# Last stage: layer norm of y from deviations that TensorE makes, in halves, with the z planes moved

**Profile.** One profiled execution on the slowest core, in us unless ns is written; L12 is line 12 of the kernel. 1 busy time (PEld: TensorE's weight loads), 2 busy tenths in 40 slices (PEclk: granted clock), 3 DMA queues, 4 the chain that ended last, 5 costly groups with the idle time before them and its releaser, 6 DMA issues.

```text
span 5406.7 us, 52241 instructions
## 1 busy us (share of the span) xinstructions
PE 3745.3 (69%) x12552; PEld 1788.9 (33%) x12552; DVE 4373.8 (81%) x3829; ACT 3599.4 (67%) x4552; POOL 3816.0 (71%) x2252
## 2 busy tenths in 40 slices
PE   7766666668776666666877666666678766666677
PEld 4322222224532222222453222222245322222224
DVE  4499999984549999998454999999845499999974
ACT  4478888852448888885245788888524578888852
POOL 2199999980219999998022999999802299999970
PEclk8889999999789999999988899999987899999998
DMA  0122222210012222221001222222100122222210
GB/s 24 40 73 74 78 79 72 79 53 9 8 40 73 76 76 79 73 76 53 9 8 45 72 79 73 79 76 77 47 11 6 46 74 79 73 76 79 74 47 7
DMA packets 120206, 307.41 MB, mean 57 GB/s; under 512 B 24196, under 2 KB 24196, under 8 KB 118756
## 3 DMA queue, kind: packets, MB, share of 16 engines
q1 hardware_dynamic: 119428, 300.24, 18.2%
q10 hardware_dynamic: 448, 3.54, 0.2%
HBM read 290.70 MB, written 5.90 MB: 55 GB/s over the span
## 4 chain that ended last, share of the span: by engine, by line
issue 29%; PE 26%; DVE 21%; ACT 19%; POOL 3%; ACTq 1%; DVEq 1%; DMA 0%; POOLq 0%; SPq 0%
PE psum L761 15%; DVE work L1229 10%; DVE psum L1215 6%; ACT work L681 5%; ACT work L667 5%; PE psum L951 2%; ACT L667 2%; POOL work L469 2%; ACT small L679 2%; PE psum L824 2%; PE psum L933 1%; POOL work L484 1%; PE psum L808 1%; ACT work L599 1%; PE psum L916 1%
## 5 line engine op out<-in xcount | busy, mean ns | idle before, releaser
L469 POOL TENSOR_TENSOR work<-work 128x768 f32<-128x768 f32 x1152 | 2078.3, 1822 | 49.1 <-ACT work L681 49.1
L951 PE MATMUL psum<-work,packed_weights 128*128 128x512 f32 (+1 forms) x4608 | 1787.8, 513 | 92.1 <-DVE work L1200 46.9
L933 PE MATMUL psum<-b_c_split_rows,state_selectors 96*128 96x512 bf16 x3168 | 815.3, 343 | 1273.4 <-DVE work L1229 1133.4
L484 POOL TENSOR_TENSOR work<-work,c_rows_spread 128x768 f32<-128x768 f32 x720 | 1317.5, 1830 | 174.8 <-DVE work L1229 174.8
L667 ACT ACTIVATE work<-work,neg_a 128x768 f32<-128x768 f32 x1152 | 1012.6, 927 | 641.6 <-PE psum L951 639.7
L1229 DVE TENSOR_TENSOR_SCAN work<-work,small,psum 128x768 f32<-128x768 f32 x768 | 1389.2, 1809 | 42.3
L681 ACT ACTIVATE work<-work,small,neg_a 128x768 f32<-128x768 f32 x1152 | 1147.6, 1023 | 24.2
L1215 DVE TENSOR_TENSOR psum<-work,psum 128x768 f32<-128x768 f32 x1152 | 1084.2, 941 | 64.5 <-POOL work L469 61.4
L951 PEld LDWEIGHTS psum<-work,packed_weights 128*128 128x128 f32 x4608 | 826.7, 200 | 856.6 <-issue 731.0
L933 PEld LDWEIGHTS psum<-b_c_split_rows,state_selectors 96*128 96x128 bf16 x3168 | 200.2, 99 | 1865.6 <-DVE work L1229 1583.4
L1229 DVE TENSOR_TENSOR_SCAN work<-work,psum 128x768 f32<-128x768 f32 x384 | 671.5, 1749 | 7.7 <-ACT work L667 1.9
(11 more groups left out here) (144 smaller groups left out, 3487.3 us busy)
## 6 DMA issues: line engine op xcount, KB each, us to landing
c_rows_spread<-c_rows SPq DMA_DIRECT2D x1440, 192.0 KB, 3.3
b_c_split_rows<-work SPq DMA_DIRECT2D x48, 144.0 KB, 3.6
scan_input<-in_x SPq DMA_DIRECT2D x4, 864.0 KB, 6.7
out<-work ACTq DMA_DIRECT2D x4, 864.0 KB, 4.8
c_rows<-dt_and_c_rows SPq DMA_DIRECT2D x4, 576.0 KB, 5.0
work<-in_xpw SPq DMA_DIRECT2D x4, 258.0 KB, 2.6
packed_weights<-in_pack SPq DMA_DIRECT2D x1, 979.5 KB
b_c_split_rows<-in_masks SPq DMA_DIRECT2D x4, 236.2 KB
```

What stands on the lines that cost most here:

```text
L469: nc.gpsimd.tensor_tensor(ring(G, t), ring(G, t), u(UX[r % 2], PC), ALU.mult)\
L484: nc.gpsimd.tensor_tensor(ring(A, t), ring(G, t), CR[:, k * PC:(k + 1) * PC], ALU.mult)\
L933: last = mm(PS[:, bank + c0 // 512, 0:cw], spread, PBC[:, 2 * which + s, at + c0:at + c0 + cw], start=True, stop=True)
L951: last = mm(PS[:, Y_BANK + c0 // 512, 0:cw], ident, ring(A, t)[:, c0:c0 + cw], start=(n == 0), stop=(n == NSTATE - 1), skip_group_check=True)
```

**Old kernel.**

| what | us |
|---|---|
| median of three runs | 5407.66 |
| the profiled execution's own time | 5408.54 |
| its span in the trace | 5406.7 |
| DVE busy in the span | 4373.8 (81%) |
| POOL busy | 3816.0 (71%) |
| PE busy | 3745.3 (69%) |
| ACT busy | 3599.4 (67%) |
| one table load on ACT, mean | 1.283 |

**Computes.**

```python
y1 = y[:, 0]
y2 = y[:, 1, :, ::-1]
y3 = swapaxes(y[:, 2].reshape(Bs, E, Ws, Hs), 2, 3).reshape(Bs, E, L)
y4 = swapaxes(y[:, 3, :, ::-1].reshape(Bs, E, Ws, Hs), 2, 3).reshape(Bs, E, L)
ys = (y1 + y2 + y3 + y4).reshape(Bs, E, Hs, Ws)      # E = 192 channels, L = 2304 positions
yn = moveaxis(ys, 1, -1)
mu = yn.mean(-1, keepdims=True)
var = yn.var(-1, keepdims=True)
yn = (yn - mu) / sqrt(var + 1e-05) * ln_g + ln_b
u = moveaxis(yn, -1, 1) * z                          # z: half of the input projection
t = relu(bn(conv2d(u, c1_w, c1_b)))                  # 1 x 1, 192 -> 384
t = relu(bn(conv2d(t, c2_w, c2_b, groups=2 * E, pad=1)))   # 3 x 3, one filter a channel
t = conv2d(t, c3_w, c3_b)                            # 1 x 1, 384 -> 96, then squeeze and excite
```

**Modification.** The y runs sum in place: a forward run of the turned group g = 1 is added to the turned piece of the sum so far, a reversed run goes back to it turned, and the Ds constants come in with the g = 0 and g = 2 runs. For g = 2 a reversed run is two operations, of 64 rows each, into `RD`: the lower half straight, the upper half turned. So y's planes are no longer joined by PE; PE multiplies with "identity minus 1/192" and "-1/192" and gets deviations from the mean directly. Planes are done in halves of three banks with a signal each. The z input is written before the last y run, the z planes of the first 128 channels come ahead of the deviations and are copied out of PSUM by ACT, and those of the other 64 follow the variance. Ln and Exp, the scaling and the gating go by halves, and the first convolution starts on a half. The weight pack grows by 320 columns.

```diff
...
+        ZG, ZA = XS[1], XS[2]
...
-                sp.wait_ge(ys_psum.sem, ys_psum.at(b))
+                sp.wait_ge(dev_psum.sem, dev_psum.at(b))
...
-                alone(pool, (ys_psum, ys_psum.at(b, 1)), (carried, carried.at(b)))
+                alone(pool, (y_out, y_out.at(b)), (carried, carried.at(b)))
...
-                act.wait_ge(y_out.sem, y_out.at(b))
-                act.wait_ge(carried.sem, carried.at(b))
-                act.wait_ge(ys_psum.sem, ys_psum.at(b, 1))
-                f(chunked(u(YA)), ps6(128), ACT.Identity, bias=small(DSUM, 128)).then_inc(ys_sb.sem, 1)
-                act.wait_ge(ys_psum.sem, ys_psum.at(b, 2))
-                f(chunked(u(YB, L, 64)), ps6(64), ACT.Identity, bias=small(DSUM + 1, 64)).then_inc(ys_sb.sem, 1)
-                act.wait_ge(yd_ready.sem, yd_ready.at(b, 1))
-                f(u(SA), u(YA), ACT.Square).then_inc(ysq_ready.sem, 1)
-                act.wait_ge(yd_ready.sem, yd_ready.at(b, 2))
-                f(u(SBQ, L, 64), u(YB, L, 64), ACT.Square).then_inc(ysq_ready.sem, 1)
-                act.wait_ge(yvar_psum.sem, yvar_psum.at(b))
-                inverse_root(u(SD), ps6(128), small(EPS5, 128), yvar_ln, yinv)
+                for h in range(2):
+                    act.wait_ge(z_psum.sem, z_psum.at(b, h + 1))
+                    f(chunked(ZA[:, half(h)]), PS[:, 2 + 3 * h:5 + 3 * h, 0:CH], ACT.Copy).then_inc(za_sb.sem, 1)
+                for k, (src, at, rows) in enumerate(((YA, SA, 128), (YB, SBQ, 64))):
+                    for h in range(2):
+                        act.wait_ge(yd_ready.sem, yd_ready.at(b, 2 * k + h + 1))
+                        f(u(at, L, rows)[:, half(h)], u(src, L, rows)[:, half(h)], ACT.Square).then_inc(ysq_ready.sem, 1)
+                for h in range(2):
+                    act.wait_ge(yvar_psum.sem, yvar_psum.at(b, h + 1))
+                    f(chunked(u(SD)[:, half(h)]), ps3(128, h), ACT.Ln, bias=small(EPS5, 128)).then_inc(yvar_ln.sem, 1)
+                for h in range(2):
+                    act.wait_ge(yvar_ln.sem, yvar_ln.at(b, h + 1))
+                    f(u(SD)[:, half(h)], u(SD)[:, half(h)], ACT.Exp, scale=-0.5).then_inc(yinv.sem, 1)
...
+                def half_plane(lhs_rhs, rows, bank, h, done):
+                    for c in range(3 * h, 3 * h + 3):
+                        for k, (lhs, rhs) in enumerate(lhs_rhs):
+                            last = mm(PS[0:rows, bank + c % 3, 0:CH], lhs, rhs(c), start=(k == 0),
+                                      stop=(k == len(lhs_rhs) - 1))
+                    last.then_inc(done.sem, 1)
+                pe.wait_ge(zg_ready.sem, zg_ready.at(b))
+                for h in range(2):
+                    half_plane([(w("z_a", C), cut(ZG[0:C, :]))], 128, 2 + 3 * h, h, z_psum)
                 pe.wait_ge(y_out.sem, y_out.at(b))
-                plane([(ident, cut(XS[0][:, :])), (ident, turned(XS[1][:, :]))], 128, ys_psum)
-                pe.wait_ge(ys_sb.sem, ys_sb.at(b, 1))
-                plane([(ident[:, 0:64], cut(XS[2][:, :])), (ident[:, 64:128], turned(XS[2][:, :]))], 64, ys_psum)
-                pe.wait_ge(ys_sb.sem, ys_sb.at(b, 2))
+                pe.wait_ge(y_low.sem, y_low.at(b))
+                for h in range(2):
+                    pe.wait_ge(za_sb.sem, za_sb.at(b, h + 1))
+                    half_plane([(w("dev_a"), cut(XS[0])), (w("minus_mean"), cut(RD))], 128, 3 * h, h, dev_psum)
+                for h in range(2):
+                    pe.wait_ge(yd_ready.sem, yd_ready.at(b, h + 1))
+                    half_plane([(w("dev_b"), cut(RD)), (w("minus_mean")[:, 0:64], cut(XS[0]))], 64, 3 * h, h, dev_psum)
                 pe.wait_ge(low_zero.sem, low_zero.at(b))
-                plane([(w("mean192"), cut(u(YA))), (w("mean192"), cut(u(YB)))], 128, ymu_psum)
-                pe.wait_ge(yd_ready.sem, yd_ready.at(b))
-                pe.wait_ge(ysq_ready.sem, ysq_ready.at(b))
-                plane([(w("mean192"), cut(u(SA))), (w("mean192"), cut(u(SBQ)))], 128, yvar_psum)
-                pe.wait_ge(yvar_ln.sem, yvar_ln.at(b))
-                pe.wait_ge(zg_ready.sem, zg_ready.at(b))
-                plane([(w("z_a", C), cut(u(ZG, L, C)))], 128, z_psum)
-                pe.wait_ge(u_ready.sem, u_ready.at(b, 1))
-                plane([(w("z_b", C), cut(u(ZG, L, C)))], 64, z_psum)
-                pe.wait_ge(u_ready.sem, u_ready.at(b, 2))
+                for h in range(2):
+                    pe.wait_ge(ysq_ready.sem, ysq_ready.at(b, h + 3))
+                    half_plane([(w("mean192"), cut(u(SA))), (w("mean192"), cut(u(SBQ)))], 128, 3 * h, h, yvar_psum)
+                for h in range(2):
+                    pe.wait_ge(yvar_ln.sem, yvar_ln.at(b, h + 1))
+                    half_plane([(w("z_b", C), cut(ZG[0:C, :]))], 64, 3 * h, h, z_psum)
                 for k in range(3):
                     plane([(wb("c1a", 128, k * 128, 128), cut(u(YA))),
                            (wb("c1bm", 128, k * 128, 128), cut(u(YB)))], 128, c1_psum,
-                          halves=[(c1_pad, c1_pad.at(b, 2 * k + h - 1)) for h in range(2)] if k else ())
+                          halves=[(c1_pad, c1_pad.at(b, 2 * k + h - 1)) if k else (u_ready, u_ready.at(b, 2 * h + 2))
+                                  for h in range(2)])
...
+                def turned_piece(ap, at):
+                    return ap.rearrange("p (h w) -> p w h", w=W)[:, at // H:(at + PC) // H, :]
+                def by_column(ap):
+                    return ap.rearrange("p (w h) -> p w h", h=H)
                 def y_run(r):
-                    at = piece_at(r)
+                    at, g, bank = piece_at(r), r // 6, two_banks(Y_BANK)
                     dve.wait_ge(y_added.sem, y_added.at(b, (r + 1) * NSTATE))
                     if r // 3 % 2 == 0:
-                        v.tensor_copy(u(YS + at, PC), two_banks(Y_BANK)).then_inc(y_out.sem, 1)
+                        if g == 1:
+                            dve.wait_ge(y_out.sem, y_out.at(b, 6))
+                            v.tensor_tensor(by_column(u(YS + at, PC)), turned_piece(XS[0], at), by_column(bank),
+                                            ALU.add).then_inc(y_out.sem, 1)
+                        else:
+                            v.tensor_copy(u(YS + at, PC), bank).then_inc(y_out.sem, 1)
                     else:
                         dve.wait_ge(y_out.sem, y_out.at(b, 3 * (r // 3)))
-                        v.tensor_tensor(XS[r // 6][:, at:at + PC], u(YS + at, PC), two_banks(Y_BANK), ALU.add)\
-                            .then_inc(y_out.sem, 1)
+                        if g == 0:
+                            v.scalar_tensor_tensor(out=XS[0][:, at:at + PC], in0=u(YS + at, PC), scalar=small(DSUM, 128),
+                                                   in1=bank, op0=ALU.add, op1=ALU.add).then_inc(y_out.sem, 1)
+                        elif g == 1:
+                            v.tensor_tensor(turned_piece(XS[0], at), by_column(u(YS + at, PC)), by_column(bank),
+                                            ALU.add).then_inc(y_out.sem, 1)
+                        else:
+                            v.scalar_tensor_tensor(out=RD[0:64, at:at + PC], in0=u(YS + at, PC, 64),
+                                                   scalar=small(DSUM + 1, 64), in1=bank[0:64], op0=ALU.add,
+                                                   op1=ALU.add).then_inc(y_low.sem, 1)
+                            v.tensor_tensor(turned_piece(RD[64:128, :], at), by_column(U[64:128, YS + at:YS + at + PC]),
+                                            by_column(bank[64:128]), ALU.add).then_inc(y_out.sem, 1)
...
+                v.tensor_scalar(ZG[0:C, :], X1[:, :], small(MG + 1), small(RSTD + 1), ALU.subtract, ALU.mult)\
+                    .then_inc(zg_ready.sem, 1)
                 y_run(RUNS - 1)
-                dve.wait_ge(ys_psum.sem, ys_psum.at(b, 1))
-                v.tensor_scalar(u(ZG, L, C), X1[:, :], small(MG + 1), small(RSTD + 1), ALU.subtract, ALU.mult)\
-                    .then_inc(zg_ready.sem, 1)
+                parts = ((YA, 128), (YB, 64))
+                for k, (at, rows) in enumerate(parts):
+                    for h in range(2):
+                        dve.wait_ge(dev_psum.sem, dev_psum.at(b, 2 * k + h + 1))
+                        v.tensor_copy(chunked(u(at, L, rows)[:, half(h)]), ps3(rows, h)).then_inc(yd_ready.sem, 1)
                 diagonals(BDIAG, w("c2w", 128, 18, 9), bdiag)
-                dve.wait_ge(ymu_psum.sem, ymu_psum.at(b))
-                v.tensor_tensor(chunked(u(YA)), chunked(u(YA)), ps6(128), ALU.subtract).then_inc(yd_ready.sem, 1)
-                v.tensor_tensor(chunked(u(YB, L, 64)), chunked(u(YB, L, 64)), ps6(64), ALU.subtract)\
-                    .then_inc(yd_ready.sem, 1)
-                dve.wait_ge(yinv.sem, yinv.at(b))
-                parts = ((YA, 128, 0), (YB, 64, 1))
-                for at, rows, k in parts:
```

(45 more changed lines are left out.)

**Outcome.** New time over old: 0.9764, so faster.

The changed kernel takes 5278.53 us, the median of four runs (5273.18 to 5281.70), against 5407.7 us: a ratio of 0.9764, 95% interval 0.9751 to 0.9777, so 129 us less. The profiled execution took 5273.18 us, with a span of 5271.4 us.

The account below looks back on a forecast made before the run. Where the change acts, a chain of single steps across PE, ACT and DVE was taken to bound the kernel, once a batch. 5407.7 - 160 (last stage) + 24 (scan loop) + 1 (weight pack) = 5273 us; likeliest 5270, range 5246 to 5292.

Parts of the forecast that it names:

- 36 us from the last y run to the first convolution: Last stage, each batch: 27 us of PE matmuls, half a Ln, a table load, half an Exp, four DVE halves; 78.8 us before.
- the longer last y run was hidden: Last stage: the longer last y run hides during PE's 27 us of matmuls, counted from the last add.
- 2 us for a first convolution: First convolution starts in halves, the second 5 us later, maybe at half pace; this gives back about 2 us.
- 40 us an image: Last stage: 40 us saved a batch, 160 in all; what follows the first convolution only moves up.
- 6 us an image: Scan loop on DVE: two more y-run operations and eight turned accesses add 6 us a batch, 24 in all.
- its own sum, 5273 us: Whole kernel: 5407.7 - 160 + 24 + 1 = 5273 us.
- 5270: Whole kernel, likeliest time in us, put below the sum as the stride on DVE may cost less than on ACT.
- The way to a slower time: Turned runs on DVE take some 6 us each, eight a batch, ending near 5420 us; chance of slower 0.02.
- The 1 us for the larger weight pack: Whole kernel: the larger weight pack adds about 1 us.

**Why the prediction was right, and where its terms were off.**

The main cause of the 129 us: in the last stage, four times, the time from the last y run to the first convolution fell from 78.8 to 36.6 us, because TensorE (PE in the rows) works there almost without a rest on fewer products. It was busy 55.5 us of that time before and 31.5 after, and it rested 23.3 us before and 5.2 after.

Changing single parts showed what carries it. With the same instructions but no work of one half beside the other, that time was 57.4 us and the kernel took 5363 us. With y joined by TensorE inside both deviation products it was 67.5 us and 5377 us; the kernel before joined y only once, so this is more than the old joining cost. With the z planes back behind the variance it was 48.0 us and 5317 us. The three losses in that time, 20.8, 30.9 and 11.4 us, add up to more than the 42.2 us gained; they are not shares of one sum.

Point by point:

- The forecast counted 36 us from the last y run to the first convolution: 84 matmuls of 0.32 us, then half a Ln, a table load, half an Exp and four halves on VectorE (DVE). Measured: 36.6 us, with TensorE busy 31.5 of them (the z product of the other 64 channels, 4.1 us, among them) and a granted clock of 0.99. Right, and the longer last y run was hidden behind the z product, as said. (For half a Ln and half an Exp it named rows that show neither; they took 1.22 and 1.11 us after, where it had 1.2.)
- It set 2 us for a first convolution whose second half comes later and which may start at half pace. Measured: 2.9 us, all of it the pace: TensorE has no rest in that convolution, and its first nine matmuls start 0.64 us apart instead of 0.32 (granted clock 0.76 in those 12.4 us). The later second half cost nothing.
- It counted nothing for the way from the last scan to the last y run. This is the step that failed in kind: the z input, put into what looked like idle time of VectorE, held up GpSimd's (POOL's) last product from 1.81 to 2.95 us, and that product is what the last add and the last y run wait for. It cost 1.15 us an image, 4.6 in all; with the z input made by ScalarE instead the product took 1.80 us and the gap went back from 4.68 to 3.53 us. The trace before had signs of it: a memset of 64x2304 on GpSimd took 3.23 us beside the same VectorE instruction, and the next one, alone, 2.01; and of 2016 products of that size, 12 took 2.5 or 3.3 us, each beside a VectorE instruction on SBUF operands.
- So 40 us an image were forecast for the last stage and 38.1 came, 152 instead of 160 in all.
- For the scan loop it counted 6 us an image, from two more operations and eight turned accesses at 1.45 us each, a size taken from ScalarE's turned write. Measured: 1.48 us a turned run, and 6.4 us a loop (in either kernel a loop takes one of two times, 3.2 us apart; this is between like ones). With the turned accesses replaced by straight ones they took 0.95 us and the loop 4.0 us less. Right; the runs that add a constant as well cost 1.00 and not 0.95 us.
- It then went from its own sum, 5273 us, to 5270 because a stride might cost VectorE less than ScalarE. That step was wrong, it cost the same: 0.53 us for 768 elements where 0.50 had been worked out. 5278.5 us lies 5 us above the sum.
- The way to a slower time, turned runs of 6 us each, did not come; no row had given that size.
- The 1 us for the larger weight pack can't be told apart: the first scan began 246.1 us after the start before, 238.3 after, and 241 to 248 in the experiments.

Where the change acts, the two traces gave 152 us in the last stage less 29 in the loops, 123 us, where the sum had 135. Another 12 us of the 135 between the traces came from the first layer, which took 978 to 997 us for four images in kernels that don't differ there; and a loop took 3.2 us more or less from image to image. So that the measured median lies only 5 us from the sum is in part luck.

**What to carry to other kernels.**

Where a chain of whole planes goes from engine to engine, first see which of them can be one product (mean and deviation here) and which work can be paid for where another engine is already the bottleneck at a lower price (31 us an image in the last stage, against joining in both products, for 6.4 us in the scan loop); then cut the rest in halves, so that TensorE doesn't rest: a rest can cost twice, once as waiting and once as half clock after it (a variance plane of 10.87 us after 5.04 us of rest, 8.01 without). Before filling an idle gap of VectorE, look at what GpSimd does in it and who waits for that: an instruction on SBUF operands alone can hold GpSimd up for its whole length. A turned f32 access could be sized here from another engine's row, in nanoseconds an element (1.9 on ScalarE, 1.9 on VectorE).

**What the runs showed of the hardware.**

GpSimd's product of two SBUF tiles ended 1.66 us after VectorE's SBUF-only instruction ended, whether that took 1.45 us (TENSOR_SCALAR) or 2.59 us (SCALAR_TENSOR_TENSOR), and took 1.8 us beside VectorE's loop instructions, which have an operand in PSUM. The Trainium skill, "SBUF — State Buffer", section "SBUF: two separate sides", says that VectorE and GpSimd share a port pair as an exclusive lock: whichever starts first, GpSimd's instruction or a VectorE one in a two-port mode or with two SBUF inputs (these only against a GpSimd instruction that reads SBUF), has it for its whole length, and the other fully blocks. This case's trace agrees, with 2.95 and 4.09 us instead of 1.81. A memset, which reads nothing, was held in the trace before by the TENSOR_SCALAR (it ended 1.96 us after it, and takes 2.01 alone) but not by the TENSOR_TENSOR of two SBUF operands that came next and ran beside it.

Turned f32 access cost the three engines that used it about the same rate: VectorE 1.48 us for 768 elements (1.9 ns each) where straight took 0.95, ScalarE 2.22 us for 1152 (1.9 ns) where straight took 1.22, and TensorE's stretch of 96 matmuls, half of them turned, 46.69 us: at 0.32 us for each straight one, a turned one of 384 columns took (46.69 - 48 x 0.32) / 48 = 0.65 us (1.7 ns).

After a rest of 4.0 us on TensorE a half z plane ran at 1.2 GHz throughout (granted clock 0.50), 4.10 us for six matmuls, where twelve without a rest took 4.08. The length of the rest alone doesn't tell: twelve such matmuls took 4.08 us after 2.42 us of rest as well, and the last add of the fourth loop, after 2.05 us of rest, ran at 2.4 GHz in the changed kernel and at a granted clock of 0.60 in the one with straight y runs.
